# Query tiles laid out by heads, half-column rotated products, and row sums turned by transposition in a latent-attention and expert kernel

## What was changed

A pair's first query tile now holds 128 columns of its first head, the second tile 128 of the second head, and the third the last 64 of both. Each tile thus holds its own columns' partners: the swapped halves are written to a tile of their own, one half by ScalarE, the other by VectorE. The parts of G for the first two tiles fill only 64 columns each, and those products write 64 partitions each. `quotients` is a step later and transposes reciprocal sums that VectorE has widened to 128x256. The order of the steps is changed.

```diff
-        abuf = sb_early("abuf", [P, 2, NQT + 1, T])
+        abuf = sb_early("abuf", [P, 2, 2 * NQT, T])
+        wide = xn[:, 2:4, :].rearrange("p t (s m) -> p t s m", s=2)
...
-            {1: "-G1", 2: "-P0", 4: "-P1 M0 -P2 M1", 5: "-N0 -N1", 6: "A0 B0 C0 M2", 7: "G0", 8: "G1 M3", 9: "A1 B1", 10: "R0 R1 R2", 11: "C1", 15: "P0 P1 P2"},
+            {2: "M0", 3: "M1", 4: "-P0 -P1 -P2 A0", 5: "-N0 -N1", 6: "B0", 7: "C0 G0", 8: "M2 M3", 9: "A1 G1", 10: "B1 R0 R1 R2", 11: "C1", 13: "N0", 15: "P0 P1 P2"},
...
-        PROLOGUE = [(0, s[0], int(s[1])) for s in "M0 X0 M1 A0 B0 x0 C0 z0 G0 M2 K0 M3 R0 R1 R2 A1 B1 C1".split()]
+        PROLOGUE = [(0, s[0], int(s[1])) for s in "M0 X0 M1 A0 B0 x0 G0 C0 M2 z0 M3 R0 K0 R1 R2 A1 B1 C1 G1".split()]
...
-            if i % 2 == 0:
-                return [(m_v[:, 0, :, j, 0:2, 0:HALF], m_v[:, 1, :, j, 0:2, 0:HALF], src)]
...
+            return [(own[0], own[1], src[:, :, :, 0:TAIL]), (rest[0], rest[1], src[:, :, :, TAIL:HALF])]
...
-            own, other = abuf[:, j, k, :], abuf[:, j, (1, 0, 3)[k], :]
+            own, other = abuf[:, j, k, :], abuf[:, j, NQT + k, :]
...
+                        if kind in "ABC":
+                            pe.wait_ge(q_swap, TURNED.index((g, kind, i)) + 1)
...
-                    mm = pe.matmul(work[u % 2][:, :], gmat[:, j, i, :], roped[:, j, i, :],
-                                   start=(i == 0), stop=(i == NQT - 1))
-                    if i == NQT - 1:
-                        mm.then_inc(wk_full, 1)
+                    if i < 2:
+                        pe.matmul(work[u % 2][i * R:(i + 1) * R, :], gmat[:, j, i, i * R:(i + 1) * R], roped[:, j, i, :],
+                                  start=True, stop=False, skip_group_check=True)
+                    else:
+                        pe.matmul(work[u % 2][:, :], gmat[:, j, i, :], roped[:, j, i, :],
+                                  start=False, stop=True, skip_group_check=True).then_inc(wk_full, 1)
...
             def quotients(n):
-                pe.wait_ge(s_inv, n + 1)
+                pe.wait_ge(s_wide, n + 1)
                 for st in range(2):
-                    for hh in range(2):
-                        mm = pe.matmul(pv_ps[hh * DC:(hh + 1) * DC, S + st * P:S + (st + 1) * P],
-                                       rsum[:, 4 * n + 2 * hh + st:4 * n + 2 * hh + st + 1].to_broadcast([P, DC]), ident[:, :],
-                                       start=True, stop=True)
...
+                    mm = pe.transpose(pv_ps[:, S + st * P:S + (st + 1) * P], wide[:, n % 2, st, :], ident[:, :])
+                mm.then_inc(r_mm, 1)
...
-                elif kind in "AB":
...
-                    act.copy(abuf[:, i, "AB".index(kind), :], work[u % 2][:, :]).then_inc(wk_out, 1)
-                elif kind == "C":
...
-                    act.copy(abuf[:, i, 2, :], work[u % 2][:, :])
-                    act.copy(abuf[0:TAIL, i, 3, :], work[u % 2][TAIL:P, :])
-                    act.copy(abuf[TAIL:P, i, 3, :], work[u % 2][0:TAIL, :]).then_inc(wk_out, 1)
+                elif kind in "ABC":
...
+                    act.copy(abuf[:, i, k, :], work[u % 2][:, :]).then_inc(q_own, 1)
+                    act.copy(abuf[0:TAIL, i, NQT + k, :], work[u % 2][TAIL:P, :]).then_inc(wk_out, 1)
...
+                elif kind in "ABC":
+                    k, n = "ABC".index(kind), TURNED.index((g, kind, i))
+                    dve.wait_ge(q_own, n + 1)
...
+                    dve.tensor_copy(abuf[TAIL:P, i, NQT + k, :], work[use(g, kind, i) % 2][0:TAIL, :]).then_inc(q_swap, 1)
...
             def inverse(n):
                 dve.wait_ge(s_exp, 4 * n + 4)
                 dve.reciprocal(rsum[:, 4 * n:4 * n + 4], psum_e[:, 4 * n:4 * n + 4]).then_inc(s_inv, 1)
...
+                dve.tensor_copy(wide[:, n % 2, :, :].rearrange("p s (h d) -> p s h d", h=2),
+                                rsum[:, 4 * n:4 * n + 4].rearrange("p (h s) -> p s h", h=2).unsqueeze(3).to_broadcast([P, 2, 2, DC])) \
+                   .then_inc(s_wide, 1)
```

More of the change, by code:

```diff
@@ L34 @@
 TAIL = 2 * HALF - P
+REST = HALF - TAIL
 WM = HG * (D + CQ)
@@ L252, in build @@
         t_mm = sem("t_mm"); t_out = sem("t_out"); t_outv = sem("t_outv")
-        r_mm = sem("r_mm"); pv_mm = sem("pv_mm"); c_half = sem("c_half"); c_sum = sem("c_sum")
+        r_mm = sem("r_mm"); s_wide = sem("s_wide"); pv_mm = sem("pv_mm"); c_half = sem("c_half"); c_sum = sem("c_sum")
         o_mm = sem("o_mm"); x1_done = sem("x1_done"); x1_stat = sem("x1_stat"); x2_std = sem("x2_std"); x2_mv = sem("x2_mv"); x2_n = sem("x2_n")
@@ L266, in build @@
         gt_mm = sem("gt_mm"); gt_ev = sem("gt_ev"); yu_mm = sem("yu_mm"); yu_ev = sem("yu_ev")
+        q_own = sem("q_own"); q_swap = sem("q_swap")
         d_iota = sem("d_iota"); w_one = sem("w_one"); sw_mm = sem("sw_mm"); sw_done = sem("sw_done")
@@ L291, in build @@
         BY_POOL = [(p, k) for p in range(NP) for k in range(NQT) if (p, k) not in BY_DVE]
+        TURNED = [s for s in USED if s[1] in "ABC"]
         def use(g, kind, i):
@@ L312, in m_parts @@
             j = i // 2
-            if i % 2 == 0:
-                return [(m_v[:, 0, :, j, 0:2, 0:HALF], m_v[:, 1, :, j, 0:2, 0:HALF], src)]
[L315 to L318, removed]
+            hd = i % 2
+            own = [m_v[:, s, :, j, hd, :].rearrange("p d (a n) -> p d a n", a=2) for s in range(2)]
+            rest = [m_v[:, s, :, j, 2, :].rearrange("p d (a i n) -> p d a i n", a=2, i=2)[:, :, :, hd, :] for s in range(2)]
+            return [(own[0], own[1], src[:, :, :, 0:TAIL]), (rest[0], rest[1], src[:, :, :, TAIL:HALF])]
         block = stack.enter_context(nc.Block())
@@ L384, in _ @@
             held = 0
-            for n, end in enumerate((WGRP, 2 * WGRP, 2 * WGRP + SPL_M * 2 * WE, 2 * WGRP + SPL_M * 2 * WE + 2 * (NQT + 1) * T)):
+            for n, end in enumerate((WGRP, 2 * WGRP, 2 * WGRP + SPL_M * 2 * WE, 2 * WGRP + SPL_M * 2 * WE + 4 * NQT * T)):
                 if n == 0:
@@ L398, in _ @@
             sp.dma_start(w_shared, w_sh).then_inc(d_sh, 16)
-            while (held + 1) * WE <= 2 * WGRP + SPL_M * 2 * WE + 2 * (NQT + 1) * T + NPG * NQT * T:
+            while (held + 1) * WE <= 2 * WGRP + SPL_M * 2 * WE + 4 * NQT * T + NPG * NQT * T:
                 load_expert(held)
@@ L532, in quotients @@
             def quotients(n):
-                pe.wait_ge(s_inv, n + 1)
+                pe.wait_ge(s_wide, n + 1)
                 for st in range(2):
-                    for hh in range(2):
-                        mm = pe.matmul(pv_ps[hh * DC:(hh + 1) * DC, S + st * P:S + (st + 1) * P],
-                                       rsum[:, 4 * n + 2 * hh + st:4 * n + 2 * hh + st + 1].to_broadcast([P, DC]), ident[:, :],
-                                       start=True, stop=True)
-                        if st == 1:
-                            mm.then_inc(r_mm, 1)
+                    mm = pe.transpose(pv_ps[:, S + st * P:S + (st + 1) * P], wide[:, n % 2, st, :], ident[:, :])
+                mm.then_inc(r_mm, 1)
             def attend(n):
@@ L565, in _ @@
                     attend(n)
+                if late == 1 and n >= 0:
                     quotients(n)
@@ L571, in _ @@
                     transposes(t + 1)
-            for n in range((TILES - 1 - ALAG) // 4 + 1, GRPS):
-                attend(n)
+            for n in range((TILES - 2 - ALAG) // 4 + 1, GRPS):
+                if n > (TILES - 1 - ALAG) // 4:
+                    attend(n)
                 quotients(n)
@@ L774, in step @@
                     act.copy(nmat[:, NPG * g + i, :], work[u % 2][:, 0:D]).then_inc(wk_out, 1)
-                elif kind in "AB":
+                elif kind in "ABC":
+                    k = "ABC".index(kind)
                     if g >= 1:
-                        await_roped(act, NPG * (g - 1) + i, 0)
-                        await_roped(act, NPG * (g - 1) + i, 1)
-                    act.copy(abuf[:, i, "AB".index(kind), :], work[u % 2][:, :]).then_inc(wk_out, 1)
-                elif kind == "C":
-                    if g >= 1:
-                        await_roped(act, NPG * (g - 1) + i, 2)
-                    act.copy(abuf[:, i, 2, :], work[u % 2][:, :])
-                    act.copy(abuf[0:TAIL, i, 3, :], work[u % 2][TAIL:P, :])
-                    act.copy(abuf[TAIL:P, i, 3, :], work[u % 2][0:TAIL, :]).then_inc(wk_out, 1)
+                        await_roped(act, NPG * (g - 1) + i, k)
+                    act.copy(abuf[:, i, k, :], work[u % 2][:, :]).then_inc(q_own, 1)
+                    act.copy(abuf[0:TAIL, i, NQT + k, :], work[u % 2][TAIL:P, :]).then_inc(wk_out, 1)
                 elif kind in "RP" and i == NQT - 1:
@@ L820, in quotient_rows @@
             def quotient_rows(n):
-                act.wait_ge(r_mm, 2 * n + 2)
+                act.wait_ge(r_mm, n + 1)
                 if n >= 2:
@@ L927, in step @@
                     last.then_inc(m_lo, 1)
+                elif kind in "ABC":
```

(20 more changed lines are left out.)

## The computation

```python
x = x + attention(layernorm(x), ctx_512)     # B=2, S=256 rows, D=256; 16 heads
x = x + experts(layernorm(x))                # 32 experts, top 4, and a shared one

# attention
q_hk  = (hidden_q @ Wq.T).reshape(Bv, Sv, H, K)              # K = 128
q_big = jnp.einsum('bshk,hkq->bshq', q_hk, w_kc_q)           # 192 columns per head
q_big = q_big * cos_q + rotate_half(q_big) * sin_q           # halves of 96 columns change places
kv_r  = kv_c * cos_k + rotate_half(kv_c) * sin_k             # 512 rows of 64
q_r   = jnp.einsum('bshq,hqr->bhsr', q_big, W_qr)
k_r   = jnp.einsum('bld,hdr->bhlr', kv_r, W_kr)
attn  = softmax(jnp.einsum('bhsr,bhlr->bhsl', q_r, k_r))
ctx_c = jnp.einsum('bhsl,bld->bhsd', attn, kv_r)
out   = jnp.einsum('bhsd,hkd->bhsk', ctx_c, w_kc_kv) @ Wo.T  # heads joined ahead of Wo
```

## Baseline

| | before |
|---|---|
| time, median of 3 | 338.19 us (337.34 to 338.6) |
| profiled execution, time and span | 339.68 us, 337.9 us |
| PE, DVE, ACT, POOL busy in the span | 298.7, 167.8, 143.4, 131.9 us |
| PE busy in 26 to 60 us | 30.40 of 34 us |
| PE busy in 60 to 180 us | 40.00, 40.00 and 39.99 of 40 us each |
| DVE busy in the same three | 21.99, 22.70 and 18.15 us |
| share of PE in the chain that ended last | 69% |

### Its profile

One profiled execution on the slowest core, in us unless ns is written; L12 is line 12 of the kernel. 1 busy time (PEld: TensorE's weight loads), 2 busy tenths in 40 slices (PEclk: granted clock), 3 DMA queues, 4 the chain that ended last, 5 costly groups with the idle time before them and its releaser, 6 DMA issues.

```text
span 337.9 us, 5588 instructions
## 1 busy us (share of the span) xinstructions
PE 298.7 (88%) x1968; PEld 215.7 (64%) x1968; DVE 167.8 (50%) x398; ACT 143.4 (42%) x330; POOL 131.9 (39%) x123
## 2 busy tenths in 40 slices
PE   3858899999999999999999999879799999993564
PEld 2644667776778767787768777556366666663243
DVE  4283552445644386543652551578624344445066
ACT  4252765566666666674753442830122222210000
POOL 0550842986009920088900000000645545367400
PEclk9997999999999999999999999998799999996767
DMA  7920006100340002400019967010314554423201
GB/s 246 401 104 0 2 0 189 64 0 2 104 146 2 2 0 82 153 2 2 0 36 373 402 239 290 9 55 1 92 50 142 160 151 139 146 80 93 78 2 62
DMA packets 16395, 34.64 MB, mean 103 GB/s; under 512 B 2544, under 2 KB 8944, under 8 KB 16368
## 3 DMA queue, kind: packets, MB, share of 16 engines
q1 hardware_dynamic: 14064, 27.98, 23.4%
q0 software_dynamic: 2304, 6.29, 6.6%
HBM read 30.07 MB, written 4.19 MB: 101 GB/s over the span
## 4 chain that ended last, share of the span: by engine, by line
PE 69%; DVE 7%; another core or an unknown queue 6%; issue 2%; ACT 1%; DMA 1%; POOL 0%; DVEq 0%; POOLq 0%; ACTq 0%
PE bank L549 9%; PE bank L639 9%; PE bank L528 8%; PE bank L477 5%; PE bank L519 5%; PE bank L499 4%; PE bank L520 4%; PE bank L660 4%; PE bank L628 3%; PE bank L425 3%; PE bank L427 3%; PE bank L426 2%; PE bank L536 2%; PE bank L447 2%
## 5 line engine op out<-in xcount | busy, mean ns | idle before, releaser
L1272 POOL DMA_INDIRECT rope<-xn_rows,idx x32 | 30.4, 951 | 92.7 <-DVE idx L1170 67.9
L954 DVE TENSOR_REDUCE nmax<-bank 128x1 f32<-128x512 f32 x64 | 41.1, 684 | 30.6 <-PE bank L520 30.6
L331 POOL TENSOR_TENSOR rtmp<-abuf,rope 128x512 f32<-128x512 f32 x21 | 27.4, 1303 | 71.5 <-issue 53.6
L808 ACT ACTIVATE prob<-bank,nmax 128x512 f32<-128x512 f32 x48 | 32.7, 684 | 35.5 <-DVE nmax L954 35.4
L639 PE MATMUL bank<-wall,nmat 128*64 (+1 forms) x256 | 32.5, 398 | 0.0
L966 DVE COPY pT<-bank 128x512 f32<-128x512 f32 x32 | 21.8, 682 | 19.2 <-PE bank L528 18.9
L549 PE MATMUL bank<-pT,kvr 128*64 128x256 f32 x256 | 31.2, 385 | 0.0
L519 PE MATMUL bank<-kdup,qsp 128*128 128x512 f32 x64 | 28.5, 445 | 1.4 <-ACT prob L808 1.4
L334 POOL TENSOR_TENSOR roped<-rtmp 128x512 f32<-128x512 f32 x21 | 27.1, 1293 | 1.6
L332 POOL TENSOR_TENSOR rtmp<-abuf,rope 128x512 f32<-128x512 f32 x21 | 27.3, 1300 | 0.0
L477 PE MATMUL bank<-roped,gmat 128*128 128x512 f32 x48 | 24.2, 632 | 3.5 <-DVE msplit L926 2.7
(11 more groups left out here) (199 smaller groups left out, 542.6 us busy)
## 6 DMA issues: line engine op xcount, KB each, us to landing
wall<-in_w_exp SPq DMA_DIRECT2D x32, 384.0 KB, 7.0
wring<-in_w_attn SPq DMA_DIRECT2D x16, 224.0 KB, 3.9
y_rows<-nmat SPq DMA_DIRECT2D x12, 256.0 KB
wring<-in_w_attn SPq DMA_DIRECT2D x4, 640.0 KB, 8.2
wring<-in_w_attn SPq DMA_DIRECT2D x4, 512.0 KB, 7.2
rope<-in_rope_q SPq DMA_DIRECT2D x1, 768.0 KB, 6.6
x_sb<-in_x SPq DMA_DIRECT2D x1, 512.0 KB, 3.5
xn_rows<-xn SPq DMA_DIRECT2D x4, 128.0 KB, 1.7
```

The costliest lines, as they stand in the source:

```text
L331: eng.tensor_tensor(t0.rearrange("p (b s) -> p b s", b=B), own.rearrange("p (b s) -> p b s", b=B), cos, ALU.mult)
L808: act.activation(probs[t % 4], s_ps[t % 3][:, :], ACT.Exp, bias=nmax[:, t:t + 1], accum_out=psum_e[:, t:t + 1]).then_inc(s_exp, 1)
L954: dve.tensor_reduce(nmax[:, t:t + 1], s_ps[t % 3][:, :], AX.X, ALU.max, negate=True).then_inc(s_max, 1)
L1272: pool.indirect_dma_start(xg[:, u % XG, :], None, xn_dram, bass.IndirectOffsetOnAxis(idx[:, 1, u:u + 1], 0)) \
```

## A guess before measuring

The prediction took TensorE to bound the attention stage and summed 338.2 - 3.3 - 1 + 1 = 334.9 us. It forecast 335.0 us, range 331.0 to 339.5, with chance 0.62 of faster by over 0.5%.

## On the chip

The edit saved 2.3% of the run time.

The changed kernel takes 331.09 us (median of 10 runs, 328.18 to 333.58) against 338.69 us for the kernel before in the same runs; the ratio is 0.9765 with a 95% interval of 0.9728 to 0.9801, so 7.6 us less.

The account below looks back on a forecast made before the run.

Parts of the forecast that it names:

- TensorE bounds the stage: Attention stage, 60 to 180 us: TensorE busy in all but 0.01 us, the chain of waits almost only its work.
- Half-column products: Rotated products: two of three in each of eight sets run side by side at half width, gaining 2.5 to 4.4 us.
- Quotients: Reciprocal sums: four half-column products take 0.46 us, the two transpositions replacing them 0.44, so nothing is gained.
- VectorE's added work: Attention stage: 24 half copies and 16 widening copies, 23 to 28 us on VectorE, mostly hidden, about 1 us lost to stalls.
- way to the other side: VectorE's queue delays query banks and row maxima 0.3 us at each of 24 swaps, 7 us: 342 us; slower, chance 0.16.
- The order: Start: first rotated product, which waited 2.7 us for VectorE, stands ahead of the key split, its bank freed sooner; 1 us gained.

## Review

### Why the prediction had the right side and half the size

Measured is a gain of 7.6 us (338.69 to 331.09 us, ratio 0.9765), where 3.3 us were forecast. The main cause is less work on TensorE in a stage that it bounds: with the rotated products (rotated query tiles times their part of G, a set of three per pair of heads) put back at full width the changed kernel lost 3.5 us, and with the quotients (the reciprocal row sums) put back as four half-column products 3.4 us, together 6.9 of the 7.6. The larger part of the miss is the second of these, which the prediction put at nothing.

The other two effects nearly cancel. The new layout by itself costs: alone it made the kernel 2.9 us slower (341.19 us). The order of the steps gains: put back to that of before in the changed kernel it cost 5.3 us, and put into the kernel before it gained 3.3 us. Of the 5.3 us, 2.0 are counted among the half-column products too, because the order of before takes two of their eight pairs apart. Counted once, 3.5 + 3.4 + 3.3 = 10.2 us stand against 10.1 between the layout alone and the changed kernel; each ratio's interval is 1.0 to 1.8 us to either side, so the close fit is partly luck.

- **TensorE bounds the stage.** Right. After the change it stays busy in all but 0.07 of the 120 us from 60 to 180 us, and each microsecond of TensorE work taken away there came out of the total: half-column products put back at full width lengthened the stretch between the second and the last product with the keys by 3.2 us and the kernel by 3.5 us.
- **Half-column products, forecast at 2.5 to 4.4 us.** Right: the three products of a set, 2.58 us before, took 2.06 in the chain, and 3.5 us of time hang on it. The estimate came from an isolated half-column pair of another step in the trace before, and not from the long interleaved run of such pairs in the products with the keys, which overlaps much better (eight 256-column products in 1.88 us, where one after the other would be 3.4). Seven of the eight sets gain so; in the first, other work stands between the two half-column products, and where they were taken apart in the order of before each took 0.98 to 1.01 us, no less than a full one. The Trainium skill (TensorEngine Tiling (Array Packing), section "Tiling Modes") says that a change of tiling mode drains TensorE, and its section "Theoretical Speedup" gives up to 2x for half columns. The trace agrees with the second: counting the 0.19 us by which the full-width product behind it is longer, the pair took 1.20 us where two full ones took 1.72, so 1.4x. It fits the first without showing a drain as such: the smaller pair used for the estimate took 0.58 us among full-width products and 0.43 behind other half-column ones.
- **Quotients, forecast to gain nothing.** This step failed, and with it 3.4 of the 4.3 us that the forecast lacked. It priced two transpositions at 0.44 us, as much as the four half-column products that they replace, because it read eight records as four transpositions, as if each were two records like a float32 matmul. The two groups of the probability transpositions (L528) in the trace before have 192 + 64 records for 64 tiles of four transpositions each, so one record is one transposition:

```profile
L528 PE MATMUL bank<-ident,prob 128*128 128x128 f32 x192 | 26.4, 273 | 0.0
...
L536 PE MATMUL bank<-ident,rsum 128*64 128x128 f32 x128 | 9.8, 273 | 0.0
L528 PE MATMUL bank<-ident,xn 128*128 128x128 f32 x64 | 9.6, 273 | 0.0
```

  Eight transpositions took 0.87 us, two take 0.22, and the four half-column products they replace took 0.44 to 0.46. Over 16 groups that is 3.5 to 3.8 us, and 3.4 us were measured by putting the products back. The Trainium skill (Perfetto Trace Analysis, section "Transposes") asks that transpositions be run as such and not as ordinary matmuls; the trace agrees, with 0.11 us for one 128x128 transposition and 0.44 to 0.46 us for the four products that do the work of two.
- **VectorE's added work, forecast at 23 to 28 us, hidden but for 1 us.** The amount was right, 24.2 us, and so was its share, 66% of the stage. That it costs only 1 us in stalls failed: with the order of before the layout, without the widening copies, cost 2.9 us. With the new order it costs about as much, by an estimate: the changed kernel without its two gains on TensorE would take 331.09 + 3.5 + 3.4 = 338.0 us, and the new order on the old layout took 334.91, 3.1 less. The way to the other side that the prediction named, VectorE's queue holding the query banks and row maxima back, is thus real at under half of its 7 us. The new order moves it: with the order of before and all else new the chain goes over row maxima, half copies and widening copies on VectorE, and in the changed kernel TensorE waits for such a copy in the start and its chain is free of VectorE from 36.6 to 200.9 us.
- **The order, forecast as 1 us in the start.** This step failed in size, and in place too. The first rotated product waited 2.7 us for VectorE, and the step took a part of this wait as won. On the old layout the new order does win it: the wait falls to 0.30 us, the next query products begin 3.7 us earlier in the trace, and the kernel gains 3.3 us. On the new layout it does not: TensorE idles 2.52 us a product earlier, until VectorE has copied half of the third query tile, and with the old start put back the kernel took 330.74 us, no more than with the new one. There the order pays in the plan of the 64 score tiles, 5.0 us in the trace from the second pair's query products to the last product with the keys (170.8 us against 175.8 with the order of before). Of these, 2.0 are the two pairs of half-column products that the plan of before takes apart. The rest goes with the waits on VectorE's queue in the chain, which is argued from the trace; no run shows which of the plan's moves takes them out.

The sum of the prediction with the measured sizes, 3.5 + 3.4 + 3.3 - 2.9, is 7.3 us, against 7.6 measured. The order brought 2.3 us more than forecast and the stalls of the layout cost 1.9 more, so that these two errors nearly cancelled is luck; what remains of the miss is the quotients. In the profiled execution the attention stage ended 10.0 us earlier, of which about 2.0 are half-rate products in the trace before, and the rest took 1.5 us longer. There the 64 small products of the routing took 3.3 us in place of 2.1, at a granted clock of 0.86 in their stretch against 0.91 before. With the old start put back those products took 2.3 us, so this differs between traces with the same code at that place; what sets it was not tried.

### What to carry to other kernels

Before pricing an operation by its records, count the records of its group against the number of operations in the code: a transposition and a float32 matmul of one shape need not have the same number. A pair of half-column products that stands alone between full-width ones gives back a good quarter of its time (0.5 of 1.72 us here), not half. When work is moved onto an engine that has room on average, the order in which it meets that engine's queue decides where the price is paid: in one order the copies sat on the chain behind the row maxima, in the other they left it between 36.6 and 200.9 us and held TensorE up in the start. Products that gain by running side by side must also be issued side by side: taken apart, two of eight pairs lost 2.0 us.

### What the runs showed of the hardware

The same first products ran at half rate for 6 to 11 records in five of the eight traced executions (steps of 0.43 us) and at full rate (0.23 us) in the other three, behind nearly the same work, and the granted clock of a page did not always show it: it reads 1.00 for 12 to 26 us of the kernel before, whose records there run at half rate until 16 us. An isolated pair of half-column products took 1.01 us until the next product began, and the full-width product behind it 1.05 us where one of three took 0.86 before. A half-column product of 512 columns that stood alone took 0.98 to 1.01 us until the next work began; a full-width one at the same places of the same plan took 0.86 to 0.94, so the lone half product saved nothing. Eight float32 transpositions of 128x128 took 0.87 us, 0.11 us each, though each record is 273 ns long.
